# Tile 6's second residual moved from VectorE to TensorE, as tile 7's is

### What does this kernel compute?

```python
x = x_in                                   # (8, 1024, 256) float32, one (1024, 256) row a core
x = layernorm(x + attn(x))                 # attn(x) = x + (u * silu(g)) @ w_out.T  (gated attention)
f = (silu(x @ Wg.T) * (x @ Wu.T)) @ Wd.T   # Wg, Wu (768, 256), Wd (256, 768) = integers / 127
out = layernorm(x + f)                     # (v - mean) / sqrt(var + 1e-5) over the 256 columns
```

### What was edited?

TensorE runs the four residual matmuls for tile 6 too, ahead of the last parts of its accumulation. VectorE's residual for tile 6 is gone with its semaphore; statistics and norm of tile 6 read the PSUM bank, and its epsilon record is scaled as tile 7's is. A duplicate definition is removed as well, which leaves the program as it is.

```diff
             stage_e_high(9)
             stage_e_high(10)
+            last_residual2(0)
             last_part_e(0, LAST_K)
             stage_e_low(10)
             stage_e_low(9)
...
-                nc.vector.memset(st2[:, 0:NT - 1, 8:9], D * LN_EPS)
-                nc.vector.memset(st2[:, NT - 1:NT, 8:9], D * LN_EPS * ROWS * ROWS).then_inc(eps_ready, 1)
+                nc.vector.memset(st2[:, 0:LAST * TT, 8:9], D * LN_EPS)
+                nc.vector.memset(st2[:, LAST * TT:NT, 8:9], D * LN_EPS * ROWS * ROWS).then_inc(eps_ready, 1)
...
             def last_sum(t):
-                if t == 0:
-                    return s2[:, LAST * TT, :]
                 return ps[:, LAST_F_BANKS[t], 0:D]
 
-            def last_residual2(t):
+            def last_statistics2(t):
                 n = LAST * TT + t
                 dve.wait_ge(last_f_filled, t + 1)
-                dve.wait_ge(x1_ready, NT)
-                nc.vector.scalar_tensor_tensor(s2[:, n, :], ps[:, LAST_F_BANKS[t], 0:D], DEQ, x_in[:, n, :],
-                                               ALU.mult, ALU.add).then_inc(last_s2_ready, 1)
-
-            def last_statistics2(t):
-                n = LAST * TT + t
-                if t == 0:
-                    dve.wait_ge(last_s2_ready, 1)
-                else:
-                    dve.wait_ge(last_f_filled, t + 1)
                 nc.vector.bn_stats(st2[:, n, 0:6], last_sum(t)).then_inc(last_st2_ready, 1)
...
             variance2(2)
-            last_residual2(0)
             last_statistics2(0)
             last_statistics2(1)
             last_layer_norm2(0)
```

More of the change, by code:

```diff
@@ L210, in post_ln_layer_kernel @@
         rstd2_ready, nmr2_ready = sem("rstd2_ready"), sem("nmr2_ready")
-        last_s2_ready, last_st2_ready, last_mv2_ready = sem("last_s2_ready"), sem("last_st2_ready"), sem("last_mv2_ready")
+        last_st2_ready, last_mv2_ready = sem("last_st2_ready"), sem("last_mv2_ready")
         last_rstd2_ready = sem("last_rstd2_ready")
@@ L930, in epsilon_records @@
                 nc.vector.memset(st1[:, :, 8:9], D * LN_EPS / 4)
-                nc.vector.memset(st2[:, 0:NT - 1, 8:9], D * LN_EPS)
-                nc.vector.memset(st2[:, NT - 1:NT, 8:9], D * LN_EPS * ROWS * ROWS).then_inc(eps_ready, 1)
-            def qk_hi_part(c):
-                dve.wait_ge(w_in[f"qk{c}"], 16)
-                nc.vector.tensor_scalar_mul(qkv_hi[:, c, QK], qkv_st[:, c, QK], WS).then_inc(qk_hi_done[c], 1)
+                nc.vector.memset(st2[:, 0:LAST * TT, 8:9], D * LN_EPS)
+                nc.vector.memset(st2[:, LAST * TT:NT, 8:9], D * LN_EPS * ROWS * ROWS).then_inc(eps_ready, 1)
             def qk_hi_part(c):
```

### What did one profiled run look like?

The page is one execution under the profiler, slowest core; times in us unless marked ns, Lnnn a source line. Parts: engine busy times, 40 slices in busy tenths (PEclk is TensorE's granted clock), DMA queues, the critical chain, the costliest instruction groups (busy, mean ns, idle before and its releaser), DMA issues.

```text
span 84.6 us, 1786 instructions; the slowest of 8 cores (82.6 to 84.6 us)
## 1 busy us (share of the span) xinstructions
PE 77.3 (91%) x611; PEld 60.5 (71%) x611; DVE 64.6 (76%) x121; ACT 54.4 (64%) x133; POOL 52.3 (62%) x89
## 2 busy tenths in 40 slices
PE   4999699999999999999999999999999999999600
PEld 1351266674687779987888988889888988888400
DVE  1106846999999999999999998996987087438750
ACT  2633299999899979960399632279551956557630
POOL 5108058799689997851289946681346387079740
PEclk9999999999999999999999999999999999999985
DMA  0978997000190480019000000000000000000474
GB/s 27 264 126 245 373 320 251 5 4 0 13 172 9 43 147 4 0 8 176 10 0 0 8 0 0 0 0 0 0 8 0 0 0 0 0 8 0 152 239 105
DMA packets 5480, 5.74 MB, mean 68 GB/s; under 512 B 352, under 2 KB 4960, under 8 KB 5472
## 3 DMA queue, kind: packets, MB, share of 16 engines
q1 hardware_dynamic: 3584, 3.80, 14.4%
q0 software_dynamic: 1328, 1.18, 9.8%
q10 hardware_dynamic: 560, 0.66, 4.0%
HBM read 5.77 MB, written 1.05 MB: 81 GB/s over the span
## 4 chain that ended last, share of the span: by engine, by line
PE 63%; ACT 11%; DMA 8%; POOL 6%; issue 4%; DVE 2%; SPq 1%; POOLq 1%; ACTq 0%
PE ps L447 25%; PE ps L484 11%; PE ps L384 9%; DMA qkv_st<-w_qkv_t 8%; PE ps L418 6%; PE ps L364 6%; PE ps L338 3%; ACT junk_x L739 3%; ACT junk_qk L747 2%; ACT junk_qk L749 2%; POOL y L1283 2%; POOL xT_l L1250 1%; POOL gate_w L1237 1%; SPq L238 1%; POOL rx L1266 1%
## 5 line engine op out<-in xcount | busy, mean ns | idle before, releaser
L1296 POOL TENSOR_TENSOR h_l<-h,h_h 128x512 f16<-128x512 f32 (+1 forms) x10 | 10.5, 1058 | 7.1 <-ACT h_h L804 7.1
L1008 DVE RECIPROCAL rec<-cum_w 128x256 f32<-128x256 f32 x8 | 13.7, 1727 | 0.0
L1060 DVE SCALAR_TENSOR_TENSOR h<-ps,h 128x512 f32<-128x512 f32 (+1 forms) x13 | 8.1, 637 | 5.4 <-PE ps L447 3.8
L804 ACT CAST h_h<-h 128x512 f16<-128x512 f32 (+1 forms) x13 | 7.5, 581 | 6.2 <-DVE h L1060 6.2
L798 ACT ACTIVATE h<-ps 128x512 f32<-128x512 f32 (+1 forms) x13 | 7.2, 562 | 5.8 <-PE ps L447 5.8
L1283 POOL TENSOR_TENSOR y<-y,rec 128x256 f32<-128x256 f32 x8 | 5.8, 727 | 4.4 <-DVE rec L1008 2.4
L447 PE MATMUL ps<-x1T_h,up_w 128*128 128x256 f16 x48 | 7.4, 273 | 0.0
L447 PE MATMUL ps<-x1T_l,up_w 128*128 128x256 f16 x48 | 7.4, 273 | 0.0
L447 PE MATMUL ps<-x1T_h,gate_w 128*128 128x256 f16 x48 | 7.4, 273 | 0.0
L447 PE MATMUL ps<-x1T_l,gate_w 128*128 128x256 f16 x48 | 7.4, 273 | 0.0
L1291 POOL TENSOR_TENSOR p_l<-pr,p_h 128x512 f16<-128x512 f32 x4 | 4.6, 1154 | 4.1 <-ACT p_h L779 4.1
(11 more groups left out here) (130 smaller groups left out, 214.6 us busy)
## 6 DMA issues: line engine op xcount, KB each, us to landing
x_in<-x SPq DMA_DIRECT2D x3, 256.0 KB, 8.0
qkv_st<-w_qkv_t SPq DMA_DIRECT2D x2, 256.0 KB, 7.2
xT_in<-x_t SPq DMA_DIRECT2D x2, 256.0 KB, 7.7
swi_st<-w_swiglu_t SPq DMA_DIRECT2D x1, 512.0 KB, 6.9
out<-s SPq DMA_DIRECT2D x2, 256.0 KB, 3.0
gate_w<-w_gate_t POOLq DMA_DIRECT2D x1, 384.0 KB, 5.5
up_w<-w_up_t POOLq DMA_DIRECT2D x1, 384.0 KB, 5.2
down_w<-w_down_t POOLq DMA_DIRECT2D x1, 384.0 KB, 6.1
```

The lines of the kernel that those rows point to most:

```text
L804: nc.scalar.copy(h_h[:, k, part], h[:, k % HB, part]).then_inc(h_hi, 1)
L1008: nc.vector.reciprocal(rec[:, g, c, :], cum_w[:, g, c, :]).then_inc(rec_ready, 1)
L1060: nc.vector.scalar_tensor_tensor(h[:, k % HB, part], halves(UP_BANKS[q])[:, part], DEQ, h[:, k % HB, part], ALU.mult, ALU.mult).then_inc(h ...
L1296: nc.gpsimd.tensor_sub(h_l[:, k, part], h[:, k % HB, part], h_h[:, k, part]).then_inc(h_lo_pool, 1)
```

### What were the times without the change?

| | |
|---|---|
| median of 3 executions (range) | 86.56 us (86.49 to 86.93) |
| the profiled execution's own time | 86.56 us |
| its span, slowest core (core 2) | 84.6 us; all cores 82.6 to 84.6 |
| mean granted TensorE clock of core 2 | 0.983 |
| busy, of the span | PE 91%, DVE 76%, ACT 64%, POOL 62% |
| chain that ended last, by engine | PE 63%, ACT 11%, DMA 8%, POOL 6%, issue 4%, DVE 2% |
| the chain behind the last matmul of tile 6 | DVE L1098 0.44 us, DVE L1108 0.44, DVE L1110 0.21, POOL L1328 0.56 and its queue 0.54, DVE L1116 0.54 |
| last store issued on the SyncE queue | 81.90 us |

### What was predicted before the run?

The prediction took the last 6 us as the bound: TensorE until tile 6's bank closes, then VectorE, GpSimd's roots and tile 7's norm to the last store. Sum: 86.56 − 0.17 = 86.39 us, range 86.05 to 86.75.

### What happened to the run time?

New time over old: 1.0039, so close to no change.

The changed kernel took 86.94 us, median of 20 runs (86.5 to 87.75), beside 86.70 us for the kernel before. The ratio is 1.0039, 95% interval 1.002 to 1.0057, which is 0.34 us slower (0.17 to 0.49); the two medians are 0.24 us apart. The median is outside the range of 86.05 to 86.75.

What follows compares the result with a forecast made beforehand.

Steps and rivals of the forecast that it cites:

- VectorE's residual of tile 6 (0.42 us) leaves the chain: In the last 6 us, VectorE's residual of tile 6, 0.42 us and a small gap on the chain, is removed.
- Both banks close 0.22 us later: On TensorE, tile 6's four added matmuls cost 0.22 us; VectorE reads tile 6's bank at 79.23 instead of 79.01.
- Tile 6's statistics take 0.39 us and their aggregate ends 0.28 us earlier: On VectorE, tile 6's statistics from the bank end at 79.62, the aggregate at about 79.85 instead of 80.13.
- GpSimd holds the first root until about 80.0 us: GpSimd is busy with shifts of tiles 4 and 5 until 79.99, so the root starts about 80.0, not 80.21.
- The last norm and store follow 0.15 to 0.2 us earlier: At the kernel's end, the second root starts near 80.58 instead of 80.76; tile 7's norm and store follow earlier.
- The time follows the last store's issue: At the kernel's end, the earlier last norm and store were carried into the whole time: 86.56 − 0.17 = 86.39 us.
- The rival in which a wait such as the stores eats the saving and the 0.22 us of matmuls remain, 86.8 us: At the end, delayed banks and another wait hide the VectorE saving: 86.8 us; slower by over 0.5% had chance 0.07.

### Why was the prediction wrong?

The prediction was 86.39 us: 0.17 us less than before, because VectorE's residual of tile 6 (0.42 us) leaves the chain and only 0.22 us of matmuls come in. Measured were 86.94 us and a ratio of 1.0039 (1.002 to 1.0057), 0.34 us slower by the ratio and 0.24 by the medians.

**The main cause is outside the work.** The kernel's time runs on behind the last instruction of the span, while the runtime closes the program on every core. The mean time less the longest span was 1.91 us before the change and 2.17 us after it, so 0.26 us were lost there. The length of this phase went with VectorE's instruction stream: 187 records of VectorE in the trace (waits included) gave 1.91 us, 186 gave 1.80 to 1.82, 185 gave 2.16 to 2.19, in eight kernels. The change had taken away one operation and one wait of VectorE. Splitting one memset at the start of the changed kernel, which left its stores and computation as they were, brought this phase to 1.82 us and the time to 0.9994 of the kernel before (0.9964 to 1.0023). Taking one memset and one wait from the kernel before, with the residual still on VectorE and no added matmul, gave it the changed kernel's closing phase, 2.19 us, and a ratio of 1.0025 (0.9999 to 1.0051). In the records most of it is one gap: semaphore 2 is raised nine times, and the sixth comes 0.47 us behind the fifth with 185 records, 0.11 with 186, 0.10 with 187. The Trainium skill, page "Runtime: NRT & Kernel Launch", sections "The ~15µs preamble/postamble breakdown" and "Semaphores 0–2 are reserved", says what stands there: the runtime adds a barrier of all engines on semaphore 2, resets of the other semaphores and another barrier. The traces agree in order and kind, with the resets of the kernel before between 0.81 and 1.48 us behind the span in core 0.

Which engine comes late to that barrier, whether it is the number of instructions or the place of the code behind them that counts, and why, was not settled; three lengths were tried. A load of 8 KB on the queue that the profile calls "instruction" moves with the late record, from 1.08 to 1.35 us behind the span in the cores of before to 1.65 to 1.93 in those of the changed kernel, but it starts behind the late record and so is not its cause.

Point by point:

- *Both banks close 0.22 us later.* Right: counted from the residual of tiles 4 and 5, the last matmul starts at 2.54 us before and 2.76 after.
- *Tile 6's statistics take 0.39 us and their aggregate ends 0.28 us earlier.* The statistics from PSUM took 0.43 us, and the aggregate ended at 3.08 us against 3.31, 0.23 us earlier.
- *GpSimd holds the first root until about 80.0 us.* Right: it started at 3.16 us, where 3.18 was forecast, with the shifts of tiles 4 and 5 ended at 3.17.
- *The last norm and store follow 0.15 to 0.2 us earlier.* Too much: the last store was issued 0.11 us earlier in every core (5.08 to 4.97). The second root waited for tile 7's aggregate, which the statistics of 0.43 us moved to 3.74 us where 3.69 was forecast. The forecast also took the old start of that root as 80.76 us, and the trace has it at 80.74.
- *The time follows the last store's issue.* This is the step that failed, in "Sum: 86.56 − 0.17 = 86.39": all that lies behind the last store was taken as fixed, though the 86.56 us and the span of 84.6 stood side by side. Besides the 0.26 us that the closing phase grew by, the stores gave back the 0.11. Tile 5's store is issued at the same time as before, and from its packets on the DMA engines are busy without a pause (346 and 338 GB/s before, 353 and 320 after) until the data of tiles 5, 6 and 7 are written. In the earliest of the eight cores the last data came 6.45 us behind the residual before and 6.48 after, and 6.45 even without the four matmuls, where the last store was issued 0.17 us earlier again. With tile 5's store left out of both kernels the saving came through: 6.44 and 6.33 us. Tiles 5 and 6 are now stored at the same instant from two queues, and tile 6's data take 0.84 instead of 0.67 us. The Trainium skill, page "DMA: Bandwidth & Descriptors", section "Queues, rings and completion order", has each DMA engine change between its queues packet by packet; the packets of these two stores do lie mixed in the trace.
- *The rival in which a wait such as the stores eats the saving and the 0.22 us of matmuls remain, 86.8 us.* Its first half held, the stores did eat the saving, and its second did not: without the four matmuls the changed kernel was no faster, 1.0054 (1.0022 to 1.0085). That 86.8 us lies near the measured time is luck.

What is left: 0.34 − 0.26 = 0.08 us, within the interval of the ratio, and nothing by the medians. The mean longest spans are 84.69 us for the kernel before (49 runs), 84.83 for the changed kernel (20 runs, timed apart from those 49), and 84.67 and 84.72 for two kernels with its computation and stores beside the kernel before. So the change itself is level inside the span, and whether it gains or loses some hundredths there is not resolved.

### What carries over to other kernels?

Before a difference of some tenths of a microsecond is explained, subtract the longest span from the time of the same run, in both kernels: here that one subtraction held most of the answer. A change that adds or removes an instruction on one engine can move the closing phase, here by 0.10 to 0.35 us in either direction, so a null variant (one memset split in two, or two merged) belongs beside any small verdict, and a small gain is to be judged by spans. Where a tail ends in several stores, look first whether the DMA engines pause between them: where they do not, issuing the last one earlier does not bring the last data earlier.

### What did the runs show of the hardware?

- The closing phase took three lengths, 1.80 to 1.82, 1.91 and 2.16 to 2.19 us, for VectorE streams of 186, 187 and 185 records. At the same count of VectorE it did not vary with TensorE's stream (611 or 615 matmuls), a store more or less, or a new tensor.
- The last three stores of a core, 128 KB each, kept its DMA engines busy at 320 to 353 GB/s until near the last data. The last data came 6.44 to 6.48 us behind the residual of tiles 4 and 5 in the earliest of the eight cores, with the last store issued at 5.08, 4.97 or 4.81 us.
- Leaving out one 128 KB store of tile 5, which had been issued 0.77 us ahead of the last store, made the kernel before 0.5% faster (0.9946, 0.9916 to 0.9977), though the last data of the earliest core came no earlier (6.44 us against 6.45). What went is the spread over the eight cores, from 0.48 to 0.04 us.
- A 128x96 memset of 0.14 us, put on VectorE between an aggregate and a norm that waits for GpSimd, delayed that norm by nothing: the two records overlap.
- The statistics of tile 7, 128x256 from PSUM, took 0.39 us in the kernel before, where its last matmul had ended 0.41 us before they began, and 0.43 in the changed one, where it had ended 0.04 us before, for the same operation on the same bank.
